# Storing the head's intermediate four image pairs at a time instead of two

## The diff under test

The number of pieces that leave together goes from 2 to 4. The buffer `x1` grows from 32 KB to 64 KB per partition, the contiguous run of a store from 2 x 64 to 4 x 64 f32 (512 to 1024 bytes) on both sides, and a store DMA from 512 KB to 1 MB. There are 32 such DMAs where there were 64, with the same bytes in all. The stores are issued after pieces 3, 7, ..., 31 where they were issued after pieces 1, 3, ..., 31. All pairs of a strip then leave together.

```diff
@@ -607,7 +607,7 @@ def head(...)
     XST = XROW // CHUNK
     SLINES = CHUNK // W
     XLINES = XROW // W
-    SRUN = 2
+    SRUN = 4
```

## What the kernel has to compute

```python
def haar_idwt(ll, lh, hl, hh):
    y00 = (ll + lh + hl + hh) * 0.5
    y01 = (ll + lh - hl - hh) * 0.5
    y10 = (ll - lh + hl - hh) * 0.5
    y11 = (ll - lh - hl + hh) * 0.5
    ...
# end of layer 0
h = gelu(batchnorm(conv1x1(h, w_c2, b_c2), bn2_g, bn2_b))
return haar_idwt(h[:, :C], h[:, C:2 * C], h[:, 2 * C:3 * C], h[:, 3 * C:])
...
x = x + _L0_conv_ref(_gn(x), ...)      # x1: the intermediate
x = x + _L1_conv_ref(_gn(x), ...)      # four sweeps over rows and columns
return x
```

## Where the time went without the edit

| | |
|---|---|
| time, median of 3 runs | 3098.29 us (3098.15 to 3100.18) |
| the profiled execution's own time | 3098.25 us |
| its span in the profile | 3096.5 us |
| TensorE matmul busy | 2767.9 us (89%) |
| VectorE busy | 1709.5 us (55%) |
| ScalarE busy | 635.6 us (21%) |
| GpSimd busy | 324.7 us (10%) |
| bytes moved by DMA | 204.45 MB, in 446357 packets |

### One profiled run, no edit

One profiled execution on the slowest core, in us unless ns is written; L12 is line 12 of the kernel. 1 busy time (PEld: TensorE's weight loads), 2 busy tenths in 40 slices (PEclk: granted clock), 3 DMA queues, 4 the chain that ended last, 5 costly groups with the idle time before them and its releaser, 6 DMA issues. The chain is left out here.

```text
span 3096.5 us, 63652 instructions
## 1 busy us (share of the span) xinstructions
PE 2767.9 (89%) x23794; PEld 2493.6 (81%) x23794; DVE 1709.5 (55%) x4905; ACT 635.6 (21%) x1429; POOL 324.7 (10%) x219
## 2 busy tenths in 40 slices
PE   5988965639999999999999978999999999999980
PEld 2464222219999999999999978999999999999980
DVE  6724778874444444566666654444444566666661
ACT  0142135536001555200000003201555200000000
POOL 0000047750000000000000422000000000000410
PEclk9998988779999999999999989999999999999995
DMA  6400049989400000000000619740000000000518
GB/s 270 177 20 2 0 125 263 264 231 244 67 0 0 0 0 0 0 0 0 0 0 1 97 38 266 185 65 0 0 0 0 0 0 0 0 0 0 91 37 198
DMA packets 446357, 204.45 MB, mean 66 GB/s; under 512 B 275680, under 2 KB 439648, under 8 KB 440032
## 3 DMA queue, kind: packets, MB, share of 16 engines
q1 hardware_dynamic: 446304, 203.76, 25.2%
HBM read 136.60 MB, written 67.11 MB: 66 GB/s over the span
## 5 line engine op out<-in xcount | busy, mean ns | idle before, releaser
L1021 PE MATMUL bank<-line,taps 128*128 128x128 f32 x20320 | 2273.5, 274 | 43.7 <-DVE line L1056 42.0
L1021 PEld LDWEIGHTS bank<-line,taps 128*128 128x128 f32 x20320 | 2272.6, 191 | 44.5 <-DVE line L1056 42.2
L1044 DVE SCALAR_TENSOR_TENSOR line<-bank,y 128x128 f32<-128x128 f32 x2032 | 676.0, 333 | 1057.4 <-PE bank L1021 1054.2
L1046 DVE SCALAR_TENSOR_TENSOR y<-bank,y 128x128 f32 (+1 forms) x1520 | 565.6, 372 | 0.0
L1001 ACT ACTIVATE y<-fresh 64x128 f32 (+1 forms) x1024 | 327.1, 319 | 652.7 <-DVE fresh L1046 646.8
L905 POOL TENSOR_TENSOR y<-y,res 128x1024 f32<-128x1024 f32 x50 | 124.5, 2535 | 2216.7 <-DVE y L1046 2112.0
L705 PE MATMUL bank<-z,c 128*128 128x512 f32 x256 | 151.1, 746 | 95.9 <-DVE x L831 93.0
L990 ACT ACTIVATE y<-y,gn_bias,gn_scale x128 | 93.7, 803 | 676.1 <-DMA y<-x_rows 674.5
L705 PEld LDWEIGHTS bank<-z,c 128*128 128x128 f32 x256 | 58.6, 241 | 187.6 <-DVE x L831 118.1
L1046 DVE SCALAR_TENSOR_TENSOR fresh<-bank,y 128x128 f32<-128x128 f32 x512 | 143.8, 281 | 0.0
L272 PE MATMUL bank<-xb,scaled 128*128 128x512 f32 x256 | 122.6, 640 | 0.0
(11 more groups left out here) (121 smaller groups left out, 581.6 us busy)
## 6 DMA issues: line engine op xcount, KB each, us to landing
xb<-in_x SPq DMA_DIRECT2D x16, 2048.0 KB, 16.9
xc<-in_x SPq DMA_DIRECT2D x32, 1024.0 KB, 10.0
x_rows<-x SPq DMA_DIRECT2D x64, 512.0 KB, 7.8
y<-x_rows SPq DMA_DIRECT2D x32, 1024.0 KB, 8.3
res<-x_rows SPq DMA_DIRECT2D x512, 64.0 KB, 2.7
out<-y SPq DMA_DIRECT2D x128, 256.0 KB, 4.8
taps<-in_kern SPq DMA_DIRECT2D x1, 1280.0 KB, 5.4
mat<-in_mats SPq DMA_DIRECT2D x1, 384.0 KB, 7.6
```

Of the source, the lines that this page charges most:

```text
L1021: last = nc.tensor.matmul(sums(c, sweep, parity), taps[:, sweep * SHIFTS + d, :], line[:, c, :, d:d + W2], start=(d == 0), stop=(d == SHIF ...
L1044: nc.vector.scalar_tensor_tensor(out=inner(line, c), in0=sums(c, sweep, parity), scalar=0.0, in1=src, op0=ALU.max, op1=ALU.add).then_inc(l ...
L1046: nc.vector.scalar_tensor_tensor(out=dst, in0=sums(c, sweep, parity), scalar=0.0, in1=src, op0=ALU.max, op1=ALU.add).then_inc(y_ready[c], 1)
```

## Measured

Slower: a run takes 2.6% more time than it did.

| | before | after |
|---|---|---|
| time, median of 4 runs | 3099.23 us (3098.15 to 3101.41) | 3180.64 us (3176.13 to 3181.02) |
| ratio | 1 | 1.0258 (95% interval 1.0241 to 1.0276) |
| span in the profile | 3096.5 us | 3179.1 us |
| DMA packets | 446357 | 413076 |
| DVE waits for the x tile | 42.8 us | 110.1 us |

The kernel became 81 us slower. The spans differ by 82.6 us, and the last two rows of the table place nearly all of it. The last piece ends 70.05 us later, of which 2.6 us were there before the first piece (its first step on the x tile starts at 429.48 us, and at 426.85 before; in the kernels of the experiments, whose code up to there is nearly the same, between 425.91 and 429.38 us, so this part is scatter). The wait between the last piece and the sweeps grew by 10.2 us. The sweeps themselves take 2407.1 us where they took 2404.7.

What follows compares the result with a forecast made beforehand. It took DVE (6.6 us a piece) and the DMA engines (0.92 busy) to bound the head's second pass. Stalls of 34 to 48 us replacing 42.8, plus 3 for the last store, gave 3102 us, range 3080 to 3130.

Steps and rivals of the forecast that it cites:

- The two limits of the stage: Second pass of the head: DVE paces pieces at 6.6 us each, with the DMA engines close behind at 0.92 busy.
- The mechanism of the loss: Head's second pass: a doubled burst queued ahead of the next x tile, two tiles held, stalling DVE 6.9 us after 7 bursts.
- a longer last store: Before the sweeps start: the exposed last store grows from 11.7 to 14.5 us, plus 3.
- Its lean to the slower side: Whole kernel: likeliest a little slower, between 6 us less and 8 us more; slower by over 0.2% given chance 0.38.
- new stalls of 34 to 48 us: DVE's x-tile waits in the head: 48 us over 7 bursts, or 34 if the landing hides, in place of 42.8.
- the rate of the longer stores: Head's stores: 1024-byte runs between 237 and 348 GB/s, taken as 290, so 4.2 MB in 14.5 us.
- a fixed cost of the packet: Head's stores: a 512-byte packet costs 45.5 ns on each of 16 engines; another 512 bytes add only 23.5 ns.
- case for a packet that gains nothing: Head's stores: if longer packets gain nothing, the burst takes 23 us and the kernel ends near 3145 us; no separate chance.
- The other side: Head's stores at 348 GB/s: burst 12 us, stalls 4.4 us or less, kernel about 3085 us; faster by over 0.2%: chance 0.33.

## Looking back

### Why the prediction was wrong

The forecast was 3102 us in a range of 3080 to 3130; the kernel took 3180.64 us.

**The cause.** Four pieces leave as one burst of 4.2 MB, which takes 22 us at 189 GB/s on the queue that also brings the x tiles. Two tiles are held, and DVE uses them up in 13.2 us; then it waits 15.7 us, seven times. Its wait for x grows from 42.8 to 110.1 us, and between waits the queue itself is idle (DMA share 0.74 where it was 0.92). The last burst, with nothing to hide it, adds 10.2 us. With the same runs and buffer, but the four stores issued one per piece, the kernel took 3078 us; with four x tiles and the burst as it was, 3080 us; with the burst in runs of 512 bytes, 3194 us. So it is the rhythm, against the tiles held, and not the packet or the buffer.

**What held.** The two limits of the stage were read rightly: 6.6 us a piece for DVE (after the change 529.51 to 536.07, again 6.6), and a DMA queue close behind. The mechanism of the loss was in the forecast as well: a longer burst ahead of the next x tile, seven stalls, and a longer last store. Its lean to the slower side was hardly more than chance, though: it set new stalls of 34 to 48 us against the old 42.8, gave slower by over 0.2% a chance of 0.38, and expected 3 us where 81 came. A slip without effect: 32 pieces of 6.56 us are 210 us, not the 213 that it gives.

**The step that failed** is the rate of the longer stores: "I take 290: 4.2 MB in 14.5 us". The forecast took 512-byte runs at 180 GB/s and 1024-byte reads at 348 GB/s, charged the difference to a fixed cost of the packet, and so put 1024-byte stores between 237 and 348. They ran at 189 to 194, below the lower bound. The two rates that were compared differed in more than their run: those reads fill 128 partitions, and each store reads 64 and goes the other way. Stores of 128 partitions ran at 284 GB/s with 512-byte runs and at 345 with 1024, so the direction made no difference there (345 against 348). With 64 partitions, then, the length of the run was not the main limit, and doubling it bought 8%. The stores of 128 partitions also went to a DRAM tensor laid out by half ahead of channel, and no run changed the partitions alone. One sign that it is the partitions stood inside the changed kernel, with nothing else altered: 270 to 300 GB/s for about a microsecond where the stores of the lower half give way to those of the upper.

The Trainium skill ("SBUF — State Buffer", section "Door 1: The DMA port swizzle") says that partitions 0 to 63 reach only 8 of 16 DMA ports, and gives 196 GB/s for them and 328 for all 128, measured at 1 MiB. The traces agree in size for 64 partitions (189 to 194 GB/s for stores of 1 MB) and in direction for 128 (284 and 345 GB/s, one below and one above the page's figure).

**The sum with the measured rate.** The forecast added up the time of four pieces: 4.8 us until the stores are issued, the burst, 3.0 for the next load, 2 for its landing, 2.4 for DVE's steps on that tile and 6.6 for the piece after. With 22 us for the burst this is 40.8 us (measured 41.95). Less the 26.4 us that four pieces compute, it is a stall of 14.4 us (measured 15.7). Seven such stalls less the old waits of 42.8 us are 58 us, and the last store adds 10: 3167 us. The remaining 14 us are the seven stalls' 1.3 us each and 5 us outside the head's pieces, of which 2.6 lie ahead of the head. The forecast's own case for a packet that gains nothing, "near 3145 us", was thus summed too low as well: by the same terms, with 23 us, it comes to about 3175 us, or 3161 if the 2 us of landing are hidden. The range ended at 3130, so it left out even that case at the time given for it.

**The other side**, stores at the reads' 348 GB/s and the kernel at 3085 us, did not come about; the rate itself was reached only by stores of all 128 partitions, at 345 GB/s.

### What to carry to other kernels

Before a transfer is made larger, compare how long its burst holds the queue with how long the tiles already loaded keep the compute engines busy; when it is longer, spread its parts between the loads, or hold more tiles. The load behind the burst belongs to the comparison: in the kernel before, the burst of 11.7 us was shorter than two pieces (13.2 us), and DVE still waited 42.8 us in 14 waits. When two rates from a profile are set against each other to price a change, check that they differ in nothing else, the number of partitions above all: here the likely limit was the store's 64 partitions, and not its 512 bytes. A falling busy share on the resource that was thought to be the bottleneck (here 0.92 to 0.74) is a mark of lost overlap.

### What the runs showed of the hardware

- A store alone on the queue moved at 180 and 194 GB/s from 64 partitions (runs of 512 and 1024 bytes), and at 284 and 345 GB/s from 128, these two into a tensor laid out by half ahead of channel.
- Where the stores of partitions 0 to 63 give way to those of 64 to 127, the changed kernel moved 270 to 300 GB/s for about a microsecond, against 189 to 194 around it.
- Loads and stores issued in turn overlap. One after the other, loads at 348 and stores at 190 GB/s would give 2 / (1/348 + 1/190) = 246 GB/s for equal bytes; the head moved 286 to 309 GB/s with one store of 1 MB between loads, and 294 to 317 with bursts and four x tiles (windows of 40 us between 480 and 640 us).
- A load of 1 MB ran at 348 GB/s with an outermost dimension of 128 on its DRAM side, and at 53 GB/s with one of 2, at a DMA share of 12.6%, although its runs were eight times as long.
